# A decoder layer on one core: cross attention's probabilities transposed in place of a second pass of scores

### Which function is being tuned?

```python
q = query.reshape(N, Q, HEADS, HEAD_DIM)
k = key.reshape(N, K, HEADS, HEAD_DIM)
v = value.reshape(N, K, HEADS, HEAD_DIM)
q = jnp.einsum('nqhd,ed->nqhe', q, Wq)
...
energy = jnp.einsum('nqhd,nkhd->nhqk', q, k)
energy = jnp.where(mask == 0, jnp.float32(-1e+20), energy)
attn = jax.nn.softmax(energy / jnp.sqrt(jnp.float32(EMBED)), axis=3)
out = jnp.einsum('nhqk,nkhd->nqhd', attn, v).reshape(N, Q, EMBED)
return out @ Wo.T + bo
...
x = x + _L0_attn_ref(_layernorm(x, axis=-1), ...)
x = x + _L0_xattn_ref(_layernorm(x, axis=-1), ctx_1024, ctx_1024, mask_Bx1xSxS2_ik1, ...)
x = x + _L0_ffn_ref(_layernorm(x, axis=-1), ...)
```

### What was edited?

The second scores of a cross unit are gone. The masked scores are kept: `max` writes them, negated and in f32, into `sc` (two units deep) and the row minimum into `nm`; the sign comes from `bdq`, which is now scaled by -0.0625. On ACT four exponentials per unit (`ex`, one per head, 112x375, with `nm` as the bias) work in place in `sc`. PE transposes them (`tp`: three stages of four transposes of 112x125, each into one bank), and ACT copies each bank into `pT` (`cp`, 125x448). `mT`, `q2` and `st` remain for self units alone. With them go the transposed mask, its load and `mkT`. The host lays out the context with its ones, so `ldctx` writes `cxp` itself, and `pad`, `cx` and one of the `ones` go. `nwc` is loaded as two more columns of `bqk`, the fourth load of the list. `ldctxT` waits for the first scores, `ldctx` for the values of two batches before. `W` also waits for `inf` of four batches before. `BIAS` and `SLACK` have new numbers for all engines, so the order of all of them is another.

```diff
-RP, RA, RC, RT = 3, 3, 3, 2
+RP, RA, RC, RT, RS = 3, 3, 3, 2, 2
...
-        "stc": (1.48, 1.62), "sts": (0.98, 1.14), "stx": (0.89, 1.07), "tm": (0.48, 0.65),
+        "tpc": (0.4, 0.56), "sts": (0.98, 1.14), "stx": (0.89, 1.07), "tm": (0.48, 0.65),
...
-SLACK = {"T": 0.3, "V": 0.15, "A": 0, "P": 0.3, "S": 0}
+SLACK = {"T": 0.18, "V": 0.04, "A": 0.0, "P": 0.33, "S": 0.0}
...
+            for j in range(4):
+                add("A", ("ex", u, j), 0.37, -10, [("V", ("max", u, j))])
+            for i in range(3):
+                add("T", ("tp", u, i), 0.4, -2000, [("A", ("ex", u, i + 1)), ("T", ("pv", before(RP)))], ("A", ("cp", u, i)))
+                add("A", ("cp", u, i), 0.43, -5, [("T", ("tp", u, i)), ("T", ("pv", before(RP)))])
...
-                e.dma_start(mti[:, b % 2, :, :], maskT[b]).then_inc(d_mk[b % 2], 16)
...
-                    e.wait_ge(p_pad, b - 1)
-                e.dma_start(cx[:, b % 2, :, :], ctx[b]).then_inc(d_cx[b % 2], 16)
+                    e.wait_ge(t_PV, turn["c", b - 2, 3] + 1)
+                e.dma_start(cxp[:, b % 2, :, :], ctx[b]).then_inc(d_cx[b % 2], 16)
...
-                    e.wait_ge(t_ST, turn["c", b - RT, 3] + 1)
+                    e.wait_ge(t_S, turn["c", b - RT, 3] + 1)
...
-            e.dma_start(bqk[:, :], bself[:, 0:8]).then_inc(l_bqk, 16)
+            e.dma_start(bqk[:, :], bself).then_inc(l_bqk, 16)
...
-            e.dma_start(nwc[:, :], bself[:, 8:10]).then_inc(l_wg, 16)
...
+                elif what == "tp":
+                    n, i = nth[k], b
+                    for m in range(4):
+                        j, c = divmod(4 * i + m, NC3)
+                        if m == 0 or c == 0:
+                            e.wait_ge(a_ex, 4 * n + j + 1)
+                        last = tr(ps[0:KC, bk, S * m:S * m + S], sc[:, n % RS, j, KC * c:KC * c + KC], S)
+                    last.then_inc(t_tp, 1)
...
-                        for j in range(4):
-                            mm(ps[0:KC, bks[j], 0:NC3 * S], idb[0:KC, 0:KC],
-                               mkT[:, b % 2, :, :].rearrange("p c n -> p (c n)"), True, False)
-                        e.wait_ge(v_q2, n + 1)
-                        for c in range(NC3):
-                            for j in range(4):
-                                p = slice(32 * j, 32 * j + 32)
-                                last = mm(ps[0:KC, bks[j], S * c:S * c + S], cxT[p, b % RT, g, KC * c:KC * c + KC],
-                                          q2[p, n % 2, 0, :], False, c == NC3 - 1)
...
-                        e.tensor_tensor_reduce(jnk[:, j % 2, :], ps[0:S, bk, 0:NK], mkb[:, b % 2, :], 1.0, -3e38,
-                                               ALU.add, ALU.max, mxz[:, n % 2, 0, c:c + 1]).then_inc(v_mx, 1)
+                        e.tensor_tensor_reduce(sc[:, m % RS, j, :], ps[0:S, bk, 0:NK], mkb[:, b % 2, :], 1.0, 3e38,
+                                               ALU.add, ALU.min, nm[:, m % RS, j:j + 1]).then_inc(v_mx, 1)
...
+                elif what == "ex":
+                    _, u_, j = stage
+                    n = nth[u_]
+                    e.wait_ge(v_mx, 4 * turn[u_] + j + 1)
+                    e.activation(sc[:, n % RS, j, :], sc[:, n % RS, j, :], ACT.Exp, bias=nm[:, n % RS, j:j + 1], scale=-1.0
+                                 ).then_inc(a_ex, 1)
+                elif what == "cp":
+                    _, u_, i = stage
+                    n = turn[u_]
+                    if n >= RP and i == 0:
+                        e.wait_ge(t_PV, n - RP + 1)
+                    e.wait_ge(t_tp, 3 * nth[u_] + i + 1)
+                    e.activation(pT[:, n % RP, 4 * S * i:4 * S * i + 4 * S], ps[0:KC, slot["tp", u_, i][0], 0:4 * S], ACT.Copy
+                                 ).then_inc(a_cp, 1)
...
                 elif what == "foldq":
-                    e.wait_ge(l_wg, 32)
+                    e.wait_ge(l_bqk, 16)
+                    e.wait_ge(l_wg, 16)
...
-                elif what == "pad":
-                    e.wait_ge(d_cx[b % 2], 16 * (b // 2 + 1))
...
-                elif what == "mkT":
...
-                    e.tensor_scalar(mkT[:, b % 2, :, :], mti[:, b % 2, :, :], 0.0, -1e20, ALU.is_equal, ALU.mult
-                                    ).then_inc(p_mkT, 1)
...
+    ctx = np.ones((NB, NK, HW), g["ctx_1024"].dtype)
+    ctx[:, :, 0:272].reshape(NB, NK, 16, 17)[:, :, :, 0:16] = g["ctx_1024"].reshape(NB, NK, 16, 16)
```

More of the change, by code:

```diff
@@ L143, in __init__ @@
         self.turn = {u: n for n, u in enumerate(UNITS)}
+        self.alike = {k: [u for u in UNITS if u[0] == k] for k in "sc"}
+        self.nth = {u: n for units in self.alike.values() for n, u in enumerate(units)}
         self.order = {e: [] for e in "TVAPS"}
@@ L177, in build @@
         add("P", ("bq", 0), 0.3, -395, [("P", ("set", 0))], at=6.0)
-        for i in range(RT + 1):
-            add("A", ("ones", i), 1.6, -380 + i if i < RT else -243, at=2.0 if i < RT else 7.0)
+        for i in range(RT):
+            add("A", ("ones", i), 1.6, -380 + i, at=2.0)
         add("A", ("late", 0), 1.2, -100, [("T", ("S", UNITS[LATE]))])
@@ L253, in unit @@
     def unit(self, u, r, needs, values):
-        add, n = self.add, self.turn[u]
-        back = lambda k: self.units[n - k] if n >= k else None
+        add, n = self.add, self.nth[u]
+        back = lambda k: self.alike[u[0]][n - k] if n >= k else None
+        before = lambda k: self.units[self.turn[u] - k] if self.turn[u] >= k else None
         self_ = u[0] == "s"
-        add("T", ("S", u), 0.85 if self_ else 0.72, r, needs + [("T", ("mT", back(2)))], [("V", ("max", u, j)) for j in range(4)],
-            at=0.0 if self_ else 16.0 if u[1] == 0 else 22.0)
+        add("T", ("S", u), 0.85 if self_ else 0.72, r, needs + [("T", ("mT", back(2)) if self_ else ("tp", back(RS), 2))],
+            [("V", ("max", u, j)) for j in range(4)], at=0.0 if self_ else 18.5 if u[1] == 0 else 26.0)
@@ L259, in unit @@
         for j in range(4):
-            add("V", ("max", u, j), 0.36 if self_ else 0.6, r - 50, [("T", ("S", u)), ("T", ("mT", back(2)))])
-        add("T", ("mT", u), 0.2 if self_ else 0.1, -4000, [("V", ("max", u, 3)), ("T", ("st", back(2)))], ("V", ("q2", u)))
-        add("V", ("q2", u), 0.38 if self_ else 0.27, -4000, [("T", ("mT", u))])
-        mask = [] if self_ else [("P", ("mkT", u[1]))]
-        add("T", ("st", u), 0.95 if self_ else 1.25, -2000,
-            [("V", ("q2", u)), ("A", ("exp", back(1), 1)), ("T", ("pv", back(RP)))] + mask,
-            [("A", ("exp", u, j // 2)) for j in range(4)])
@@ L509, in decoder_kernel @@
         plan = Plan()
[L510 removed]
+        order, slot, turn, nth = plan.order, plan.slot, plan.turn, plan.nth
         ps = root.enter_context(nc.psum_tensor("ps", [128, 8, 512], f32))
@@ L519, in decoder_kernel @@
         wom = sbuf(root, "wom", [128, 2, 256])
-        nwc = sbuf(root, "nwc", [128, 2])
+        bqk = sbuf(root, "bqk", [128, 10])
+        nwc = bqk[:, 8:10]
         rw_sb = sbuf(root, "rw_sb", [S, 4, 256])
@@ L697, in freed @@
             if what == "st":
-                return a_pT, 2 * turn[i] + j // 2 + 1
+                return a_pT, 2 * nth[i] + j // 2 + 1
+            if what == "tp":
+                return a_cp, 3 * nth[k] + i + 1
             if what == "combine":
@@ L701, in freed @@
             if what in ("mT", "pv"):
-                return (v_q2, a_oT)[what == "pv"], turn[i] + 1
+                return (a_oT, turn[i] + 1) if what == "pv" else (v_q2, nth[i] + 1)
             if what in ("xnT", "nrm", "onT", "oproj"):
@@ L873, in _ @@
                 elif what == "mT":
-                    n, kind = turn[b], b[0]
-                    e.wait_ge(v_mx, 4 * n + 4)
-                    for i in range(2 if kind == "s" else 1):
+                    n = nth[b]
+                    e.wait_ge(v_mx, 4 * turn[b] + 4)
+                    for i in range(2):
                         last = tr(ps[:, bk, S * i:S * i + S], mxz[:, n % 2, i, :], S)
@@ L879, in _ @@
                 elif what == "st":
+                    _, b, g = stage[1]
+                    n = nth[stage[1]]
+                    for j in range(4):
+                        mm(ps[0:S, bks[j], 0:2 * S], idb[0:S, 0:S], cmT[:, :, :].rearrange("p a n -> p (a n)"),
+                           True, False)
+                    e.wait_ge(v_q2, n + 1)
+                    for i in range(2):
+                        for j in range(4):
+                            p = slice(32 * j, 32 * j + 32)
+                            last = mm(ps[0:S, bks[j], S * i:S * i + S], kT[p, b % 2, i, g, :], q2[p, n % 2, i, :],
+                                      False, i == 1)
+                    last.then_inc(t_ST, 1)
+                elif what == "tp":
[6 more added lines that the diff above has]
+                    last.then_inc(t_tp, 1)
+                elif what == "pv":
                     kind, b, g = stage[1]
```

182 lines of the change are left out of this document (77 added, 105 removed), and 22 rows, old and new, of tables (BIAS, COST).

### What does the profiler show before the change?

The page is one execution under the profiler, slowest core; times in us unless marked ns, Lnnn a source line. Parts: engine busy times, 40 slices in busy tenths (PEclk is TensorE's granted clock), DMA queues, the critical chain, the costliest instruction groups (busy, mean ns, idle before and its releaser), DMA issues.

```text
span 446.9 us, 12574 instructions
## 1 busy us (share of the span) xinstructions
PE 416.4 (93%) x4571; PEld 305.1 (68%) x4571; DVE 294.9 (66%) x997; ACT 226.5 (51%) x623; POOL 172.0 (38%) x230
## 2 busy tenths in 40 slices
PE   7985999999999999999999798799999999999997
PEld 6764776776767757666656554456557788888985
DVE  4644686768667776776767569874346768778663
ACT  5112224343444454445455446467777666766653
POOL 5505141313344635434302478743702333543310
PEclk9988899999999999999999889899999999999999
DMA  8884722494535403011100123343561422122102
GB/s 208 160 250 166 253 84 83 138 265 150 132 136 129 157 3 99 5 37 47 33 1 24 48 77 115 108 145 126 186 171 72 143 77 65 58 66 70 45 15 59
DMA packets 22379, 46.98 MB, mean 105 GB/s; under 512 B 2848, under 2 KB 13288, under 8 KB 22320
## 3 DMA queue, kind: packets, MB, share of 16 engines
q1 hardware_dynamic: 18864, 34.87, 25.6%
q0 software_dynamic: 3056, 10.10, 8.4%
q10 hardware_dynamic: 400, 1.22, 0.9%
HBM read 27.83 MB, written 18.35 MB: 103 GB/s over the span
## 4 chain that ended last, share of the span: by engine, by line
PE 68%; DVE 7%; DMA 6%; issue 6%; ACT 6%; SPq 4%; POOL 3%; DVEq 0%; ACTq 0%; POOLq 0%
PE ps L801 60%; PE ps L804 8%; DMA nwc<-in_bself 3%; DMA xs<-xs_d,idg 2%; ACT pT L1570 1%; SPq L760 1%; ACT u L1627 1%; ACT u L1625 1%; DMA kv<-kd_d,idk 1%; DVE jnk L1243 1%; SPq L736 1%; DVE mxz L1248 1%; SPq L728 1%; DVE kd L1425 1%; DVE on L1258 1%
## 5 line engine op out<-in xcount | busy, mean ns | idle before, releaser
L1570 ACT ACTIVATE pT<-ps 125x672 f32<-125x672 f32 (+1 forms) x96 | 60.6, 666 | 83.9 <-PE ps L801 83.9
L1243 DVE CUSTOM_DVE_ANT_0 jnk<-ps,mkb 112x375 bf16<-112x375 f32 x128 | 63.1, 544 | 13.6 <-PE ps L801 13.6
L801 PE MATMUL ps<-wm,xsT 128*128 x168 | 63.5, 516 | 1.4 <-ACT xsT L1620 0.9
L801 PEld LDWEIGHTS ps<-wm,xsT 128*128 128x128 f32 x168 | 31.0, 198 | 21.7 <-issue 20.0
L801 PE MATMUL ps<-cxT,cqT 32*112 32x375 f32 x256 | 28.8, 517 | 2.6 <-ACT pT L1570 1.6
L1839 POOL TENSOR_TENSOR qg<-okb,dc 112x256 f32<-112x256 f32 x16 | 11.9, 744 | 46.3 <-ACT okb L1668 46.3
L801 PE MATMUL ps<-q,cxT 32*125 32x112 f32 x768 | 29.5, 282 | 0.0
L801 PEld LDWEIGHTS ps<-q,cxT 32*125 32x125 f32 x768 | 23.8, 183 | 7.6 <-issue 7.6
L1779 POOL DMA_INDIRECT xs_d<-y,idu x16 | 16.1, 1003 | 26.4 <-DVE idu L1330 23.3
L1248 DVE TENSOR_REDUCE mxz<-ps 112x2 f32<-112x224 f32 x64 | 20.8, 384 | 7.3 <-PE ps L801 7.0
L801 PE MATMUL ps<-mkT,idb 125*125 125x336 bf16 x128 | 24.2, 312 | 1.0 <-ACT sq L1600 0.3
(11 more groups left out here) (245 smaller groups left out, 1026.5 us busy)
## 6 DMA issues: line engine op xcount, KB each, us to landing
kd_d<-kd SPq DMA_DIRECT2D x21, 384.0 KB, 2.5
xs_d<-xs SPq DMA_DIRECT2D x8, 896.0 KB, 6.9
wm<-in_wmoe SPq DMA_DIRECT2D x8, 768.0 KB, 4.6
cxT<-in_ctxT SPq DMA_DIRECT2D x32, 93.8 KB, 3.5
cx<-in_ctx SPq DMA_DIRECT2D x8, 375.0 KB
mki<-in_mask SPq DMA_DIRECT2D x8, 164.1 KB
mti<-in_maskT SPq DMA_DIRECT2D x8, 164.1 KB
out<-xbo SPq DMA_DIRECT2D x8, 112.0 KB, 1.9
```

What stands on the lines that cost most here:

```text
L801: return e.matmul(o, l, r, start=start, stop=stop)
L1243: e.tensor_tensor_reduce(jnk[:, j % 2, :], ps[0:S, bk, 0:NK], mkb[:, b % 2, :], 1.0, -3e38, ALU.add, ALU.max, mxz[:, n % 2, 0, c:c + 1]).t ...
L1570: e.activation(pT[0:w, n % RP, 2 * i:2 * i + 2, 0:m], ps[0:w, b0:b1 + 1:b1 - b0, 0:m], ACT.Exp).then_inc(a_pT, 1)
```

### What were the times without the change?

| | before |
|---|---|
| median of 3 runs | 462.02 us (459.71 to 462.4) |
| span of the profiled execution | 446.9 us |
| PE busy | 416.4 us, 93% of the span |
| PEld busy | 305.1 us, 68% |
| DVE busy | 294.9 us, 66% |
| ACT busy | 226.5 us, 51% |
| POOL busy | 172.0 us, 38% |
| mean granted clock of PE | 0.977 |

### What happened to the run time?

The kernel now needs 3.1% less time.

The kernel after takes **443.4 us** (median of 4 runs, 442.19 to 444.23) against 460.87 for the kernel before beside it (458.3 to 462.4): a recorded ratio of 0.969, 95% interval 0.962 to 0.975. Ratios here are taken over the faster runs of each kernel alone (those within 1.5% of its fastest), so they need not be the quotient of the medians, which is 0.962. The forecast was 446, range 433 to 460.

What follows compares the result with a forecast made beforehand. TensorE was taken as the limit through cross attention, with a stop at the start. Terms -7.1 - 8.1 - 3.7 + 2 + 1 = -15.9 us on a 446.9 us span give 431.0; with 15.1 outside it, 446 us, range 433 to 460.

Steps and rivals of the forecast that it cites:

- the likeliest case: Whole kernel: the forecast of 446 us holds, within 440 to 454; chance 0.53.
- What lies outside the span: Whole kernel: median 462.0 us lies 15.1 above the profiled span of 446.9, and that part stays untouched.
- Twelve transposes at 1.32 us: PE, each cross unit: twelve transposes at 0.11 us replace 1.69 us of work, saving 0.37; 8.1 and 3.7 us in all.
- The oT rows of four: PE: the nearest existing row, four transposes in 0.44 us, 0.11 each, used to price the new twelve.
- the lone transpose with 0.15: PE: pricing by the single transpose of the maxima gives 1.8 us for twelve, a loss of 0.11 per unit.
- The start: Before cross attention: PE's 4.21 us stop and 2.9 us of slow clock go, 7.1 us saved; foldq starts near 24 to 26.
- ScalarE: Cross attention: exponentials and copies cost 3.20 us per unit instead of 1.26; ScalarE is 97% full after 203.
- the 3 us taken back: Cross attention: 2 us added back after 203 for a nearly full ScalarE, 1 us added for the first stretch.
- The second half at 0: After cross attention: same work in another order, taken as 0 us, bounds 4 either way.
- At no cost: DVE, POOL and loads: maxima stay at 544 ns, POOL loses sixteen conversions, later context loads stay hidden; 0 us.
- The clock (rival c): Cross attention: runs of twelve transposes lower PE's granted clock, 50 us of it giving 469 us; chance 0.05.

Runs made afterwards that it cites:

- the second profile: Kernel before, unchanged, profiled once more: 464.2 us (median of 10 runs); the profiled execution has a span of 462.5 us.
- plain transfers: POOL's sixteen indirect scatters of y made plain transfers of the same size, in both kernels: before 448.6 us (460.4 beside it), after 439.0 us (443.4).
- the gated run: Kernel after with five of POOL's sixteen expert-weight products (fold) waiting for a count of DVE's maxima: 438.5 us, ratio to before 0.959.
- without the bias: Kernel after with the exponentials of sc taken without their bias column nm: 438.4 us.
- the run that loads only them on it: Kernel before with the norm weights as columns of the fourth load, so foldq's other semaphore counts the router weights alone: 460.1 us against 463.3.
- the doubled run: Kernel after with each group of four transposes of sc done twice: 472.6 us.

### Why the prediction came out right, step by step

The time came out 2.6 us under the forecast, inside the likeliest case's own range. That is luck in part, for two errors stood against each other: without late updates the change is worth 9.6 us, where the forecast had 15.9, and the late updates gave 4 to 7.5 that it did not have.

**What lies outside the span: wrong.** The forecast took 15.1 us outside the span as a part of the kernel. It is 2. The profiled execution was one without late updates; the second profile has them, inside its span, and the times of the others are like its own. It could have been seen: front and prediction held a span and a median 15 us apart, and no row for the difference. The step "that part is not touched" failed: the change did touch it, for 4 to 7.5 us.

**Twelve transposes at 1.32 us: too low.** This term is the one that was mis-sized. A unit's old work took 55.2 / 32 = 1.73 us from start to next start, idle time taken out, in the kernel before with plain transfers (1.69 forecast). The twelve transposes take 51.7 / 32 = 1.61 in the kernel after with them. The distance inside a row is 0.109 us, as forecast, and 1.31 for twelve. But the first or the last of a row takes 0.20 in about half of the rows, next to matmuls of another shape, and transposes that wait for an exponential stand further apart: at a clock of 1.00 a unit's twelve take 50.4 / 32 = 1.58 in the gated run and 47.7 / 32 = 1.49 without the bias. A row in the time line of PE of after:

```profile
95.25 1.56 PE L820 MATMUL ps<-cst,sc 112*125 112x112 f32 x12
96.65 0.35 PE L820 MATMUL ps<-cst,on 112*128 112x112 f32 x2
```

And one near the end of its cross phase:

```profile
211.84 1.82 PE L820 MATMUL ps<-cst,sc 112*125 112x112 f32 x12
213.59 0.59 PE L817 MATMUL ps<-pT,cxp 125*32 125x112 f32 x16
```

1.40 us from start to next start in the one, 1.75 in the other. So a unit saves 0.11, not 0.37, and all 32 save 3.5 us instead of 11.8. The oT rows of four, from which the 0.11 was taken, hold a row's distance but too little of its ends; the lone transpose with 0.15 was the bound that stood nearer.

**The start: right in kind, half in size.** The stop for xn and the slow clock behind it are gone. But the first cross scores come 3.5 us earlier (49.90 to 46.37), or 4.4 in the pair with plain transfers, where 7.1 was forecast. `foldq` did not start at 24 to 26. That step misread: the router weights and the norm weights raised one semaphore to 32 in all, and its sixteenth count, at 23.7, need not be the router weights' last; the thirty-second came at 36.6. The weights themselves landed at 33.8 in the run that loads only them on it. In the kernel before, 3 us on POOL took most of the stop away; in the new one the second mask and the copy no longer stand there either.

**ScalarE: right in its lengths, its price too small.** Exponentials 0.61 us long and 0.498 apart when they follow each other (0.57 and 0.47 forecast), copies 0.423 apart (0.44): 3.26 us per unit against 3.20. ScalarE is busy for 91% of the last 35 us. PE's waits for the copies and exponentials of cross units are 2.3 us in all (1.1 + 0.9 + 0.3), near the 3 us taken back. But 11.8 us less on ScalarE shortened the kernel by 5, so the price is larger than those waits; part of it lies in the distances of the transposes.

**The second half at 0: right as a net.** 199.9 and 198.0 us, or 197.2 and 197.4 in the pair with plain transfers. But "same work in another order" hid what the order is worth: with the old numbers that half takes 220.7.

**At no cost: right for DVE and the loads, wrong for POOL.** The maxima stay at 544 ns, and no wait of PE's is for a context. What was left out is that POOL's products, moved together by the new order, keep DVE from its SBUF operands: 2.5 us of PE's time, in this profile 6.8 us at the low clock behind it, and 4.9 us of the median, as the gated run shows.

**The clock (rival c): out.** It fell with a wait of 2.5 us (129.6) and around the end of cross attention, not in rows of transposes. In the doubled run one low stretch begins within a row of 24 (granted clock 0.79 from 144 to 152), 1.3 us behind a wait of 1.7; the other rows of 24 and more stand at 1.00.

As a sum on like spans, 462.5 to 440.4: PE's idle time falls by 10.2 us (40.4 to 30.2; 6.1 less at the start, 4.7 less in the cross phase, 0.5 more behind it), the units give 5.7 (57.7 to 52.0), and 6.2 are the rest of PE's work, during which the clock was low for some 20 us instead of 34. How much of the idle time the new order alone would have saved with the old units is not shown.

### What carries over to other kernels?

Compare the profiled execution's span with the spans or times of the others before summing on it: a difference of 3% is a mechanism that has not been found yet, and a change of order can move it. A row of short matmuls costs its distance and its two ends; price both from rows of the same length. A table that fixes the order belongs to one set of stages: change a stage and keep the numbers, and the kernel may lose more than the change brings.
